# Narrow attentions of an eight-core transformer kernel: zeros behind the norm, a bank of its own for the second tile's queries, high halves ahead of copies, half of the bank copies on VectorE

## The chip, the cores and the metric

The kernel runs on the 8 cores of one Trainium2 chip. Two cores share one of four sequences, but each computes its whole attention by itself and nothing is exchanged. The metric is the device time in microseconds of the slowest core. A core has TensorE (matmuls, transposes, PE in the profile), VectorE (DVE), ScalarE (ACT), GpSimd (POOL) and SyncE (SP, issues DMAs), which run their own programs side by side and wait for one another by semaphores.

## The reference, cut to what matters

Four layers, each `x = x + attention(norm(x))` and `x = x + ffn(norm(x))`, on `(4, 256, 512)` float32. Layers 0 and 2 have a narrow attention: 32 query heads of 16 columns. Layer 0 has 8 key and value heads and rotates queries and keys; layer 2 has one key and value head, no rotation, and a bias by distance:

```python
q = (hidden_states @ Wq).reshape(b, s, NUM_HEADS, HEAD_DIM)
kv = hidden_states @ Wkv
k, v = (kv[..., :HEAD_DIM], kv[..., HEAD_DIM:])
scores = jnp.einsum('bqhd,bkd->bhqk', q, k) * scale
bias = slopes[:, None, None] * (pos[None, None, :] - pos[None, :, None])
scores = jnp.where(causal[None, None], scores + bias[None], -jnp.inf)
attn = jax.nn.softmax(scores, axis=-1)
out = jnp.einsum('bhqk,bkd->bqhd', attn, v).reshape(b, s, h)
return out @ Wo
```

## The kernel before

A core holds the 256 tokens of its sequence as two tiles of 128 (`BOTH` is tiles 0 and 1). The program is a row of stages (attention, feed-forward, four times); in each, every engine has its list of instructions written out by hand, in the order in which it runs them, and the order is only what the code says: there is no scheduler. A stage of an engine begins when `wait_passed` finds that the others have finished the stage before. Weights of the next stage are loaded by SyncE's queue while a stage runs.

`narrow_attention` (L1448 on) is called for layer 0 with `rope` true and for layer 2 with `rope` false. Its work is this:

- **Norm.** VectorE takes the statistics, ScalarE the reciprocal root, and VectorE writes the normalised tiles `xn` (L239, two `TENSOR_SCALAR`). TensorE runs eight matmul records on constants before them (`keep_warm`, L262), then transposes each tile of `xn` (L1906) into a bank; ScalarE copies tile 0 (L1790) and VectorE tile 1 (L1687) into `xT`.
- **Projections** (`project`, L1823): for each tile the keys and values into bank `summed1`, the queries into bank `summed0`. TensorE's order is keys 0, queries 0, keys 1, turning of keys 0, queries 1.
- **Halves.** For scores in float32 from faster matmul operands, queries and keys are split in a high half (rounded, made by ScalarE: `high_keys` L1742, `high_queries` L1754) and a low half (the rest, made by VectorE: `low_keys` L1645, `low_queries` L1657), laid side by side in `q_pad` and `k_pad`. In layer 2 both read the projection straight from its bank; in layer 0 they read the rotated copy in SBUF.
- **Turning in** (`turn_in`, L1842): TensorE transposes `q_pad` and `k_pad`, four 128 by 128 blocks to a bank, into two banks `turned0` and `turned1` in turn, and `take_turned` copies each bank into `qT` (L1563) or, in two pieces of 64 rows, `kT` (L1568). A bank can be filled again only when its last content is taken. A tile of queries has four banks, a tile of keys two in layer 0 and one in layer 2. The bank number is a use's place in the list `arrivals`, modulo 2. In layer 2 queries 0 go to banks 1, 0, 1, 0, keys 1 to bank 1, and queries 1 to banks 0, 1, 0, 1.
- **Who copies.** ScalarE copies all, but for those of `taken_by_vector`: queries of tile 1 in bank 1.
- **Loop** over 32 heads: `score` (L1858), `mask_scores` on VectorE (L1671), exponentials on ScalarE (L1769), scaling, transposes, products with the values, output projection (L1895).

`kT` has blocks that must be zero, and `v_pad` holds the values in a field of zeros. GpSimd writes the zeros (`weights.zero` L328, `memset` L1593). In layer 0 it first waits until both tiles of `xn` are written; in layer 2 it starts at once.

`Uses` keeps the semaphores of a bank that serves several uses in turn: `wait_free` (before TensorE fills it), `wait_full`, `wait_empty`.

## Time and profile before

| | |
|---|---|
| median of 3 runs | 652.68 us (651.79 to 652.85) |
| profiled execution | 657.17 us |
| its span, slowest core (core 2) | 654.7 us |
| spans of the eight cores | 637.0 to 654.7 us |
| PE busy | 588.1 us (90%) |
| DVE busy | 443.6 us (68%) |
| ACT busy | 385.9 us (59%) |
| POOL busy | 87.1 us (13%) |

The span is the time from the first to the last instruction of the slowest core; the execution is 2.5 us longer. The profiled execution lies 4.5 us above the median of the other runs. Busy time counts instructions in work, not waits. "Idle before" in a timeline row is how long the engine stood before it, and the name behind the arrow is what ended that. The granted clock is the share of TensorE's full clock (2.4 GHz) that it had in a stretch.

### The profile page before, as it was taken

To read this page: it belongs to the slowest core of one execution; us is meant where nothing else is said; L and a number is where in the kernel's file an instruction comes from. 1 tells how busy PE (TensorE), PEld (TensorE's weight loads), DVE (VectorE), ACT (ScalarE), POOL (GpSimd) and SP (SyncE) were. 2 spreads that over 40 slices of the span, in tenths; PEclk is the share of its full clock that TensorE was granted. 3 is DMA by queue.
4 is the path that set the end of the run, shared out by engine and by line. 5 is a ranking of instruction groups with operands and counts; after the bars stand their busy time and mean duration, and the time that the engine had idled before them with its cause. 6 is when DMAs were issued, how large, how long until landed. Compare 5 with 4: busy or idle time off the path is not lost. (4 is left out here: it accounts for less than half of the span.)

```text
span 654.7 us, 10947 instructions; the slowest of 8 cores (637.0 to 654.7 us)
## 1 busy us (share of the span) xinstructions
PE 588.1 (90%) x3510; PEld 488.6 (75%) x3510; DVE 443.6 (68%) x1379; ACT 385.9 (59%) x1176; POOL 87.1 (13%) x105
## 2 busy tenths in 40 slices
PE   4899999978999989989867999888999899999876
PEld 2589975767888878878755899647985578988753
DVE  1678744777678878788854654418873679989743
ACT  1588831376868769577533643228982468778540
POOL 4501002213231333222200000100000000000000
PEclk9868888877899999999997999988999999999989
DMA  7500009557599999975352910200004866451100
GB/s 193 178 2 2 2 2 291 155 145 191 133 239 208 298 295 287 273 174 129 66 129 75 323 53 1 61 13 2 2 2 135 347 228 240 162 225 65 66 1 16
DMA packets 26168, 88.46 MB, mean 135 GB/s; under 512 B 9104, under 2 KB 11280, under 8 KB 20736
## 3 DMA queue, kind: packets, MB, share of 16 engines
q0 software_dynamic: 5360, 40.37, 24.0%
q1 hardware_dynamic: 20752, 47.40, 22.2%
q8 instruction: 28, 0.46, 0.3%
q14 instruction: 28, 0.23, 0.1%
HBM read 87.50 MB, written 0.26 MB: 134 GB/s over the span
## 5 line engine op out<-in xcount | busy, mean ns | idle before, releaser
L1769 ACT ACTIVATE L_attn_probs<-L_attn_masked,L_attn_neg_max 128x128 f32<-128x128 f32 (+1 forms) x128 | 57.7, 458 | 1.2 <-DVE L_attn_neg_max L1671 1.1
L1883 PE MATMUL L_attn_heads_out<-L_attn_probsT,L_attn_v_pad 128*128 128x128 f32 x384 | 58.1, 294 | 0.0
L1883 PEld LDWEIGHTS L_attn_heads_out<-L_attn_probsT,L_attn_v_pad 128*128 128x128 f32 x384 | 53.1, 211 | 0.0
L172 PE MATMUL L_attn_summed<-L_attn_weights_w_in_high,L_attn_xT_high 128*128 128x256 f32 (+1 forms) x128 | 46.9, 367 | 1.1 <-DVE L_attn_xT_low L846 1.0
L1671 DVE CUSTOM_DVE_ANT_0 L_attn_masked<-L_attn_scores,mask 128x128 f32<-128x128 f32 (+1 forms) x128 | 40.6, 354 | 10.6 <-PE L_attn_scores L1858 10.5
L172 PE MATMUL L_attn_summed<-L_attn_weights_w_in_low,L_attn_xT_high 128*128 128x256 f32 (+1 forms) x128 | 44.6, 348 | 0.0
L172 PE MATMUL L_attn_summed<-L_attn_weights_w_in_high,L_attn_xT_low 128*128 128x256 f32 (+1 forms) x128 | 44.5, 348 | 0.0
L1779 ACT COPY L_attn_probsT<-L_attn_turned 128x384 f32<-128x384 f32 x64 | 30.4, 475 | 14.0 <-PE L_attn_turned L1867 12.0
L1680 DVE TENSOR_SCALAR L_attn_probs<-L_attn_probs,L_attn_r_total 128x128 f32<-128x128 f32 (+1 forms) x128 | 36.2, 325 | 2.3
L1858 PE MATMUL L_attn_scores<-L_attn_kT,L_attn_qT 128*128 128x128 f32 (+1 forms) x128 | 35.0, 358 | 2.6 <-DVE L_attn_neg_max L1671 2.3
L1867 PE MATMUL L_attn_turned<-ident,L_attn_probs 128*128 128x128 f32 x192 | 35.5, 299 | 0.2
L1382 PE MATMUL L_attn_heads<-L_attn_weightsT,L_attn_v 128*128 128x128 f32 x192 | 27.2, 287 | 8.2 <-DVE L_attn_weightsT L1018 8.0
L1382 PEld LDWEIGHTS L_attn_heads<-L_attn_weightsT,L_attn_v 128*128 128x128 f32 x192 | 24.8, 199 | 12.5 <-DVE L_attn_weightsT L1018 11.8
L1999 POOL TENSOR_TENSOR X<-X,L_ffn_weights_b_out 128x512 f32<-128x512 f32 x3 | 3.9, 1317 | 221.2 <-DVE L_ffn_xn L239 221.2
L982 DVE CUSTOM_DVE_ANT_0 L_attn_masked<-L_attn_scores,L_attn_weights_mask 128x128 f32<-128x128 f32 x64 | 17.9, 322 | 22.8 <-PE L_attn_scores L1352 22.3
L172 PE MATMUL L_attn_summed<-_attn_weights_w_out_high,L_attn_outT 128*128 128x512 f32 x64 | 28.3, 442 | 3.1 <-DMA L_attn_weights_w_out_low<-in_L_attn_w_o 3.1
L1364 PE MATMUL L_attn_scores<-L_attn_qf,attn_weights_first_whole 128*128 128x128 f32 x192 | 26.1, 284 | 3.7 <-ACT attn_weights_first_whole L1177 3.7
L1364 PEld LDWEIGHTS L_attn_scores<-L_attn_qf,attn_weights_first_whole 128*128 128x128 f32 x192 | 24.3, 196 | 5.6 <-ACT attn_weights_first_whole L1177 4.7
L1191 ACT ACTIVATE L_attn_probs<-L_attn_masked,L_attn_neg_max 128x128 f32<-128x128 f32 x64 | 26.6, 426 | 3.1 <-DVE L_attn_neg_max L982 2.2
L172 PEld LDWEIGHTS L_attn_summed<-L_attn_weights_w_in_high,L_attn_xT_high 128*128 128x128 f32 x128 | 25.6, 200 | 3.8 <-issue 1.2
L1177 ACT ACTIVATE attn_weights_first_whole<-L_attn_key_log,L_attn_R 128x32 f32<-128x32 f32 (+2 forms) x96 | 28.1, 374 | 0.0
L172 PEld LDWEIGHTS L_attn_summed<-L_attn_weights_w_in_high,L_attn_xT_low 128*128 128x128 f32 x128 | 25.5, 199 | 2.9
(293 smaller groups left out, 1736.8 us busy)
## 6 DMA issues: line engine op xcount, KB each, us to landing
L_attn_weights_w_in_high<-in_L_attn_w_in POOLq DMA_DIRECT2D x8, 1536.0 KB, 13.7
L_attn_weights_w_in<-in_L_attn_w_in SPq DMA_DIRECT2D x8, 1536.0 KB, 8.5
L_attn_weights_w_in_low<-in_L_attn_w_in POOLq DMA_DIRECT2D x7, 1536.0 KB, 11.9
_attn_weights_w_out_high<-in_L_attn_w_o POOLq DMA_DIRECT2D x8, 1024.0 KB, 10.2
L_attn_weights_w_out_low<-in_L_attn_w_o POOLq DMA_DIRECT2D x8, 1024.0 KB, 9.9
L_attn_weights_w_out<-in_L_attn_w_o SPq DMA_DIRECT2D x8, 1024.0 KB, 9.7
L_ffn_weights_w<-in_L_ffn_w SPq DMA_DIRECT2D x3, 1024.0 KB, 9.7
L_ffn_weights_w_in<-in_L_ffn_gate_w SPq DMA_DIRECT2D x1, 2752.0 KB, 24.5
```

What stands on the lines that cost most here:

```text
L172: last = nc.tensor.matmul(out, a, b, start=start and n == 0, stop=stop and n == len(pairs) - 1)
L1177: nc.scalar.activation(kf[n][:, i, 0:cols], key_log[:, key0:key0 + cols], ACT.Exp, bias=R[:, block0 + i:block0 + i + 1]).then_inc(kf_ready, 1)
L1191: nc.scalar.activation(probs[:, k, SEEN[t]], masked[:, k, SEEN[t]], ACT.Exp, bias=neg_max[:, h, t:t + 1], scale=-1.0, accum_out=total[:, h ...
L1364: last = nc.tensor.matmul(k.tile[:, i * P:(i + 1) * P], kf[n][:, i, :], qf[:, :, at:at + BLK], start=True, stop=True)
L1382: last = nc.tensor.matmul(heads[t][:, h * P:(h + 1) * P], v[:, u % 2, key, :], weightsT[:, h % 2, j * P:(j + 1) * P], start=(key == 0), st ...
L1671: nc.vector.tensor_tensor_reduce(masked[:, h % KEPT, SPAN[t]], scores[k][:, SPAN[t]], core.mask[:, SPAN[t]], 1.0, 3e38, ALU.add, ALU.min, ...
L1680: nc.vector.tensor_scalar(probs[:, h % KEPT, SPAN[t]], probs[:, h % KEPT, SPAN[t]], r_total[:, h, t:t + 1], None, ALU.mult).then_inc(probs ...
L1769: nc.scalar.activation(probs[:, k, SPAN[t]], masked[:, k, SPAN[t]], ACT.Exp, bias=neg_max[:, h, t:t + 1], scale=-1.0, accum_out=total[:, h ...
L1779: nc.scalar.copy(probsT[:, h % KEPT, :], bank.tile[:, 0:SCORE_COLS]).then_inc(bank.emptied, 1)
L1858: last = nc.tensor.matmul(scores[h % 2][:, SPAN[t]], qT[:, g, t * P:(t + 1) * P], kT[:, s, kg, 0:(t + 1) * P], start=True, stop=True)
L1867: last = nc.tensor.transpose(bank.tile[:, j * P:(j + 1) * P], probs[:, h % KEPT, j * P:(j + 1) * P], ident[:, :])
L1883: last = nc.tensor.matmul(heads_out[quarter % 2][:, t * P:(t + 1) * P], values, probsT[:, h % KEPT, block_at:block_at + P], start=(at == 0 ...
```

## The change

In layer 2 (`rope` false), four edits:

1. GpSimd waits for both tiles of `xn` before it writes zeros, as it does in layer 0.
2. The queries of tile 1 are projected into the bank `scores1`, which is not used before the second head's scores. `queries_in[t]` names the bank of a tile's queries, and all that waited for `summed[0]` waits for that.
3. ScalarE makes the high halves of queries 1 before it copies banks of queries 0.
4. VectorE takes all banks number 1 of queries 0, keys 1 and queries 1, ScalarE those numbered 0. VectorE's new copies stand behind its low halves of queries 1.

In layer 0, VectorE also takes the second bank of keys 1, between the second rotation and the low halves of queries 1; the rest is as before.

```diff
@@ Uses
-    def __init__(self, layer, name, uses):
-        self.tile = layer.bank(name)
+    def __init__(self, layer, name, uses, tile=None):
+        self.tile = layer.bank(name) if tile is None else tile
@@ narrow_attention
-        summed = [Uses(L, "summed0", [("q", t) for t in BOTH] + [("wo",)]),
+        summed = [Uses(L, "summed0", [("q", t) for t in BOTH if rope or t == 0] + [("wo",)]),
                   Uses(L, "summed1", [("kv", t) for t in BOTH] + [("wo",)])]
         scores = [L.bank(f"scores{k}") for k in range(2)]
+        queries_in = [summed[0], summed[0] if rope else Uses(L, "second", [("q", 1)], scores[1])]
...
-            return use[:2] == ("q", 1) and bank_of[use] == 1
+            return bank_of[use] == 1 and (use[1] == 1 or not rope and use[0] == "q")
@@ gpsimd
             core.wait_passed(pool, number - 1)
+            pool.wait_ge(ln.xn_ready, ln.before + TPS)
             if rope:
-                pool.wait_ge(ln.xn_ready, ln.before + TPS)
                 pool.wait_ge(padded, 32)
@@ vector
-                    .then_inc(split_ready[QUERIES] if rope else summed[0].emptied, 1)
+                    .then_inc(split_ready[QUERIES] if rope else queries_in[t].emptied, 1)
...
                 rotate(1, QUERIES, 1, 2)
+                dve.wait_ge(zeroed, SLOTS)
+                for use in uses("k", 1):
+                    if taken_by_vector(use):
+                        take_turned(dve, nc.vector.tensor_copy, use)
                 low_queries(1, 0, 2)
                 low_queries(1, 1, 2)
             else:
                 for t in BOTH:
                     low_keys(t)
                     low_queries(t)
-            dve.wait_ge(zeroed, SLOTS)
+                dve.wait_ge(zeroed, SLOTS)
+                for use in uses("q", 0) + uses("k", 1):
+                    if taken_by_vector(use):
+                        take_turned(dve, nc.vector.tensor_copy, use)
@@ scalar
             high_keys(1)
-            take_all("q", 0)
-            for part in range(2 if rope else 1):
-                high_queries(1, part, 2 if rope else 1)
+            if rope:
+                take_all("q", 0)
+                for part in range(2):
+                    high_queries(1, part, 2)
+            else:
+                high_queries(1)
+                take_all("q", 0)
@@ tensor, project
-                summed[k].wait_free(pe, ("q", "kv")[k], t)
+                bank = (queries_in[t], summed[1])[k]
+                bank.wait_free(pe, ("q", "kv")[k], t)
@@ tensor, turn_in
-                    summed[0].wait_empty(pe, "q", t)
+                    queries_in[t].wait_empty(pe, "q", t)
```

ScalarE, entry of layer 2's attention, before (`L_attn_summed` and `L_attn_scores` are banks, `kT` and `qT` the turned keys and queries):

```order
L1568 CAST L_attn_kT<-L_attn_turned 64x128 x2
L1742 CAST L_attn_weights_k_pad<-L_attn_summed 128x2x16 x2
L1563 CAST L_attn_qT<-L_attn_turned 128x4x128 x4
L1754 ACTIVATE L_attn_weights_q_pad<-L_attn_summed 128x32x16 x2
L1568 CAST L_attn_kT<-L_attn_turned 64x128 x2
L1563 CAST L_attn_qT<-L_attn_turned 128x4x128 x2
```

and now:

```order
L1570 CAST L_attn_kT<-L_attn_turned 64x128 x2
L1751 CAST L_attn_weights_k_pad<-L_attn_summed 128x2x16 x2
L1763 ACTIVATE L_attn_weights_q_pad<-L_attn_scores 128x32x16 x2
L1565 CAST L_attn_qT<-L_attn_turned 128x4x128 x4
L1778 ACTIVATE L_attn_probs,L_attn_total<-L_attn_masked,L_attn_neg_max 128x128
```

The high halves have moved ahead of the copies and read the other bank; the copies of keys 1 and two of the query copies are gone from ScalarE (the four that are left are two banks of each tile).

VectorE at the same place, before:

```order
L1645 TENSOR_TENSOR L_attn_weights_k_pad<-L_attn_summed,L_attn_weights_k_pad 128x2x16
L1650 COPY L_attn_v_pad<-L_attn_summed 128x8x16
L1657 SCALAR_TENSOR_TENSOR L_attn_weights_q_pad<-L_attn_summed,L_attn_weights_q_pad 128x32x16
L1563 CAST L_attn_qT<-L_attn_turned 128x4x128
L1671 ISA L_attn_masked,L_attn_neg_max<-L_attn_scores,mask 128x128
```

and now:

```order
L1647 TENSOR_TENSOR L_attn_weights_k_pad<-L_attn_summed,L_attn_weights_k_pad 128x2x16
L1652 COPY L_attn_v_pad<-L_attn_summed 128x8x16
L1659 SCALAR_TENSOR_TENSOR L_attn_weights_q_pad<-L_attn_scores,L_attn_weights_q_pad 128x32x16
L1565 CAST L_attn_qT<-L_attn_turned 128x4x128 x2
L1570 CAST L_attn_kT<-L_attn_turned 64x128 x2
L1565 CAST L_attn_qT<-L_attn_turned 128x4x128
L1673 ISA L_attn_masked,L_attn_neg_max<-L_attn_scores,mask 128x128
```

Two copies of queries 0 and the two of keys 1 stand behind the low halves of queries 1 and ahead of the first copy of queries 1.

## Rows read from the trace of the kernel before

**Rows 1.** Cores: span and mean granted TensorE clock of each

```profile
core 0: 644.0 us, clock 0.963
...
core 2: 654.7 us, clock 0.929
```

**Rows 2.** Timeline, core 2, norm of layer 2's attention: start, us, what [idle before]

```profile
420.22 0.67 POOL L328 MEMSET L_attn_kT<- 64x256 f32 x2 [84.19 <-DVEq L2306]
...
420.94 2.02 POOL L1593 MEMSET L_attn_v_pad<- 128x2304 f32 x1
...
421.63 2.07 DVE L239 TENSOR_SCALAR L_attn_xn<-X,moments,L_attn_rstd 128x512 f32<-128x512 f32 x2 [0.68 <-ACT L_attn_rstd L249]
...
423.30 1.11 PE L1906 MATMUL L_attn_turned<-ident,L_attn_xn 128*128 128x128 f32 x8 [1.53 <-DVE L_attn_xn L239]
```

**Rows 3.** The same timeline, first tile's values and second tile's query projection

```profile
427.22 0.29 DVE L1650 COPY L_attn_v_pad<-L_attn_summed 128x128 f32<-128x128 f32 x1
...
433.86 0.69 DVE L1657 SCALAR_TENSOR_TENSOR L_attn_weights_q_pad<-L_attn_summed,L_attn_weights_q_pad 128x512 f32<-128x512 f32 x1 [6.35 <-ACT L_attn_weights_q_pad L1754]
...
434.61 3.70 PE L1823 MATMUL L_attn_summed<-L_attn_weights_w_qkv,L_attn_xT 128*128 128x512 f32 x8 [1.00 <-DVE L_attn_weights_q_pad L1657]
```

**Rows 4.** The same timeline, second tile's queries up to the first scores

```profile
441.15 1.09 ACT L1754 ACTIVATE L_attn_weights_q_pad<-L_attn_summed 128x512 fp32r<-128x512 f32 x2
...
442.27 0.69 DVE L1657 SCALAR_TENSOR_TENSOR L_attn_weights_q_pad<-L_attn_summed,L_attn_weights_q_pad 128x512 f32<-128x512 f32 x1 [7.12 <-ACT L_attn_weights_q_pad L1754]
...
443.02 1.09 PE L1842 MATMUL L_attn_turned<-ident,L_attn_weights_q_pad 128*128 128x128 f32 x8 [1.81 <-DVE L_attn_weights_q_pad L1657]
...
443.71 0.58 ACT L1563 CAST L_attn_qT<-L_attn_turned 128x512 fp32r<-128x512 f32 x1 [1.07 <-PE L_attn_turned L1842]
...
444.44 0.47 PE L1858 MATMUL L_attn_scores<-L_attn_kT,L_attn_qT 128*128 128x128 f32 x2 [0.33 <-ACT L_attn_qT L1563]
```

**Rows 5.** TensorE lines (ns min/median/max, first to last start): cores 0, 0, 2, 7

```profile
L1906 PE MATMUL L_attn_turned<-ident,L_attn_xn x8: 272/272/328, 412.5 to 413.4; 128*128 128x128 f32 x8
...
L1823 PE MATMUL L_attn_summed<-L_attn_weights_w_qkv,L_attn_xT x32: 193/434/697, 413.9 to 423.6; 128*128 128x32 f32 x16, 128*128 128x512 f32 x16
...
L1823 PE MATMUL L_attn_summed<-L_attn_weights_w_qkv,L_attn_xT x32: 193/497/1201, 424.7 to 437.7; 128*128 128x32 f32 x16, 128*128 128x512 f32 x16
...
L262 PE MATMUL L_attn_turned<-mask,ident x8: 487/806/847, 419.8 to 423.8; 128*128 128x384 f32 x8
```

**Rows 6.** Timeline, core 2, entry of layer 0's attention

```profile
9.44 1.00 DVE L239 TENSOR_SCALAR L_attn_xn<-X,moments,L_attn_rstd 128x512 f32<-128x512 f32 x2 [2.67 <-ACT L_attn_rstd L249]
...
14.12 0.69 DVE L1687 COPY L_attn_xT<-L_attn_turned 128x512 f32<-128x512 f32 x1 [3.68 <-PE L_attn_turned L1906]
...
14.21 7.79 POOL L1593 MEMSET L_attn_v_pad<- 128x9216 f32 x1
...
29.71 1.25 PE L1842 MATMUL L_attn_turned<-ident,L_attn_weights_k_pad 128*128 128x128 f32 x8 [0.24 <-ACT L_attn_qT L1563]
...
30.75 0.42 DVE L1657 SCALAR_TENSOR_TENSOR L_attn_weights_q_pad<-L_attn_rotated,L_attn_weights_q_pad 128x256 f32<-128x256 f32 x1 [0.19 <-ACT L_attn_weights_q_pad L1754]
...
31.22 2.35 ACT L1568 CAST L_attn_kT<-L_attn_turned 64x512 fp32r<-64x512 f32 x4
...
32.52 2.28 PE L1842 MATMUL L_attn_turned<-ident,L_attn_weights_q_pad 128*128 128x128 f32 x8 [1.57 <-ACT L_attn_kT L1568]
```

**Rows 7.** Windows of core 2: us, busy of PE, PEld, DVE, ACT, POOL, granted clock, DMA

```profile
427.00:428.00 1.00, 1.00 (x2) 0.34 (x1) 0.41 (x2) 0.00 (x0) 0.00 (x0) 0.50 0.00 0
...
432.00:433.00 1.00, 1.00 (x8) 0.70 (x6) 0.00 (x0) 0.25 (x1) 0.00 (x0) 1.00 0.00 0
```

**Rows 8.** Output projections of layer 0's attention on cores 0 and 2; window of core 2

```profile
L1895 PE MATMUL L_attn_summed<-L_attn_weights_w_o,L_attn_outT x16: 592/592/697, 58.1 to 89.3; 128*128 128x512 f32 x16
...
L1895 PE MATMUL L_attn_summed<-L_attn_weights_w_o,L_attn_outT x16: 698/698/813, 57.7 to 95.0; 128*128 128x512 f32 x16
...
44.00:46.00 2.00, 2.00 (x17) 2.00 (x17) 1.77 (x11) 1.89 (x7) 0.00 (x0) 0.81 0.00 0
```

More of the change, by code:

```diff
@@ L1546, in sources @@
                 return (x.rearrange("p (h d) -> p h d", d=HD) for x in (rotated[:, t, 0:QN], rotated[:, t, QN:NR]))
-            return (summed[0].tile.rearrange("p (h d) -> p h d", d=HD),
+            return (queries_in[t].tile.rearrange("p (h d) -> p h d", d=HD),
                     summed[1].tile[:, 0:HD].rearrange("p (h d) -> p h d", d=HD))
@@ L1751, in high_queries @@
                 else:
-                    summed[0].wait_full(act, "q", t)
+                    queries_in[t].wait_full(act, "q", t)
                 for copy in (0, 1):
@@ L1820, in project @@
                 at, n = ((0, QN), (QN, QKV - QN))[k]
-                summed[k].wait_free(pe, ("q", "kv")[k], t)
+                bank = (queries_in[t], summed[1])[k]
+                bank.wait_free(pe, ("q", "kv")[k], t)
                 for c in range(C):
-                    last = nc.tensor.matmul(summed[k].tile[:, 0:n], ln.xT[:, c, t * P:(t + 1) * P],
+                    last = nc.tensor.matmul(bank.tile[:, 0:n], ln.xT[:, c, t * P:(t + 1) * P],
                                             w_qkv[:, c, at:at + n], start=(c == 0), stop=(c == C - 1))
-                last.then_inc(summed[k].filled, 1)
+                last.then_inc(bank.filled, 1)
             def turn_in(use):
```

## Prediction

> **What bounds the kernel now.** I read the cores first. The eight cores share no data while they run, and the time is that of the slowest. Core 2 ends last with 654.7 us at a mean granted clock of 0.929; core 0 has 644.0 us at 0.963, and the other six lie from 637.0 to 653.6 us [rows 1]. So an edit counts if it shortens what each core does in series, and the TensorE clock that a core gets moves it by microseconds too. The other two views are the timeline and the windows of the stretch that is edited: the entry of the narrow attention of layer 2 (412 to 446 us), and of layer 0 (8 to 38 us). In an entry the engines work one after another, so their busy shares over the span say nothing here; one has to see who starts when.
>
> The timeline of layer 2's entry shows three stops of TensorE, each with a name behind it. First, the norm: VectorE takes 2.07 us for two normalisations while GpSimd zeroes v_pad for 2.02 us, and the transposes start only behind the first of them, after 1.53 us of idle; the same pair in layer 0, where the zeros wait for the norm, takes 1.00 us [rows 2, 6]. Second, the projection of the second tile's queries starts 1.00 us after TensorE is free, since it writes the bank from which ScalarE and then VectorE (0.69 us) still read the first tile [rows 3]. Third, ScalarE makes the high halves of those queries only behind four copies of query banks: the projection ends at 438.31 (start 434.61 plus 3.70), the high halves start at 441.15, and TensorE stands 1.81 us before the next transposes. The first scores start at 444.44, 6.13 us after the projection's end [rows 4].
>
> **The change part by part, layer 2.**
>
> (A) Zeros wait for the norm. In the pair of 2.07 us the second normalisation is plain work; without the memsets beside them I take the pair at layer 0's 1.00 us. That is 1.07 us [rows 2, 6], all of it on the path, since transposes, the copies of xT and the projections follow each other. On core 7 it is less: there the warming products in front are twice as long (median 806 ns against 486 on most cores) and the last of them starts at 423.8 us [rows 5], only 0.3 us ahead of the transposes; TensorE itself would be free only some 0.3 to 0.5 us earlier. Ends of this term: 0.5 and 1.07; I take 1.07, since core 2 has the form of six cores of eight. What hides the memsets in the new place: they start when both normalisations are done, about 422.65 us, take 0.67 and 2.02 us [rows 2] and end at 425.4. Their first user, VectorE's copy of the values behind the first key projection, stood at 427.22 [rows 3] and comes 1.07 us earlier, at 426.15. So 0.7 us of cover is left on core 2; on a core at the high clock it is about nothing, but that VectorE waits 0.1 us there costs nothing, as it then idles until the queries arrive. Does the memset slow what VectorE does beside it now? In layer 0 VectorE's copy of xT out of a bank takes 0.69 us beside the 7.79 us memset of v_pad [rows 6], and an instruction as wide out of a bank in layer 2, with no memset about, takes 0.69 us as well [rows 3]. The Trainium skill, SBUF — State Buffer, section "SBUF: two separate sides", says that the port pair shared by VectorE and GpSimd is an exclusive lock: who starts first has it for the whole instruction and the other fully blocks. The trace agrees: the pair ends at 423.70 us, 0.74 us behind the end of the memset, hardly more than the 0.5 us of one normalisation. By that rule a memset that starts later could block a later VectorE instruction as a whole, which would take back up to 2.02 us; the copy of 0.69 us in layer 0 speaks against it.
>
> (B) A bank of its own. Behind the key transposes nothing holds back the second query projection but its own bank, which is free. TensorE's idle of 1.00 us goes [rows 3]. Between 0.9 and 1.0; I take 1.0. The scores that use this bank later come behind the transposes, which wait for the low halves anyway.
>
> (C) High halves ahead of the copies, and half of the banks on VectorE. Counted from the projection's end E, with durations from rows 4. High halves E to E+1.13; low halves on VectorE (0.69) to E+1.85. Only then does VectorE take the first bank of queries, since in its program the copies stand behind both low halves: at 0.69 us a copy it is free at E+2.55. TensorE needs that for the third query bank (four transposes, 0.65 us until their reader can start), ready at E+3.25; the fourth is ready at E+3.8. VectorE copies the third until E+3.95, and TensorE then turns the keys, one transpose where a bank of queries has four, which VectorE has copied by about E+4.9. ScalarE copies the fourth (0.59) until E+4.4, TensorE turns the first bank of the second tile until E+5.1, ScalarE copies it until E+5.7, and the first scores start at E+5.75. Before: E+6.13. So this gives 0.4 us, not the 1.09 + 0.69 of the work that is pulled ahead: VectorE's first copy is now what is late. Ends: 0.0 (eight handovers each 0.05 us longer) and 1.1 (the 1.81 us stop gone, less the 0.69 us of VectorE's first copy).
>
> Layer 2 together: 1.07 + 1.0 + 0.4 = 2.5 us.
>
> **(D) Layer 0** has only one edit that acts: VectorE takes the second bank of second-tile keys, two copies, ahead of its low halves. Before, ScalarE did four such copies (2.35 us from 31.22), and TensorE's transposes of the second tile's queries waited for the first two, until 32.52 [rows 6]. Now the keys are turned at 30.96, VectorE copies until 32.35 (two at 0.69, as a bank of queries costs it), and its low halves of 0.42 us, which were done at 31.17, end at 32.8. The first transposes start 0.3 us later, but the second four no longer wait for ScalarE (its four copies ended at 33.57), so the first scores come at about the old time. I take 0.1 us; ends -0.3 and +0.4.
>
> (E) The clock. During layer 2's projections core 2 was granted half of the clock (0.50, that is 1.2 GHz) in the window 427 to 428 us, after the 1.53 us stop for the norm, and 1.00 (2.4 GHz) again in 432 to 433 [rows 7]. From the first transposes to the last projection's matmul it needed 14.4 us (423.3 to 437.7), core 0 11.1 us (412.5 to 423.6) [rows 2, 5]: 3.3 us. Its longest matmul there has 1201 ns, core 0's 697. Four of the eight cores have the 1201. The change takes 1.07 of the 1.53 us of idle away, and I expect that fewer cores fall. Reckoned like this, two of the four lost 3.3 us and two 1.6: 9.8 us over eight cores, 1.2 in the mean. Ends 0 and 3.3; I take 1.0.
>
> **The sum.** 2.5 + 0.1 + 1.0 = 3.6 us. The profiled execution took 657.17 us (span 654.7), 4.5 us above the median of the runs, and would take 653.6. From the median of 652.68 it gives **649.1 us**, 0.55% less. About 0.2% (1.3 us) is what a measurement of this kernel can tell from no change.
>
> **The rivals.**
>
> 1. The clock stays high through every core's projections. For it: the fall on core 2 comes right behind a stop of TensorE that mostly goes. Against: the third stop (1.81 us) stays in another form, since TensorE idles from about E+1.0 to E+2.6. Then (E) lies between 9.8 / 6 = 1.6 us, the mean of the six slower cores, and the 3.3 of core 2; at 2.1 it is 2.6 + 2.1 = 4.7 us, so 648.0 us. The Trainium skill, TensorE: Matmul & The Clock Gate, Part 1, says that the default state is the slow one and that activity releases it; the half clock right behind the stop agrees with it.
>
> 2. The clock falls at the head of the loop instead. The idle of about 1.6 us between the second and third query bank is new in this place (before, the 1.81 us stood further back). A core that drops there pays in the loop, where TensorE is full. Then (E) is zero and about 1 us of the rest goes: 652.7 - 1.6 = 651.1 us.
>
> 3. The change is done but gives only its first part: the second projection ends 1 us earlier, yet ScalarE and VectorE are what the entry waits for, and (C) comes out at minus 1 by VectorE's queue of low halves, copies, keys. Then 652.7 - 1.1 = 651.6 us.
>
> 4. Slower: TensorE, closer packed, is cut to 0.81 in layer 2's attention as it is in layer 0's on six cores. Place: the loop over heads. Price: from the first to the last output projection layer 0's attention takes 31.2 us on core 0 and 37.3 on core 2, where a window shows 0.81 [rows 8]; so 6.1 us, and 652.7 - 2.6 + 6.1 = 656.2 us. It decides as soon as it hits the slowest core once. Against it: the cores reach layer 2 far apart (412.5 us on core 0, 423.3 on core 2), core 2 shows 1.00 at 432 us [rows 7], and the change moves all cores alike. The Trainium skill, same page, Part 1, puts a cut to 13/16 on a die where a third core starts dense matmuls; the 0.81 of layer 0 agrees.
>
> **How the numbers follow.** Forecast 0.45, rival 1 0.25, rival 2 0.17, rival 3 0.09, rival 4 0.04. Faster than 0.2%: the forecast and rival 1 whole, nearly all of rival 2 (1.6 us) and a third of rival 3 (1.1 us, just below the bound): 0.90. Same: 0.07. Slower: 0.03. The range goes from 646.6 (rival 1 with (C) at 1.1 and (E) at 2.8) to 651.4 (rival 2); outside are rivals 3 and 4 in the main and the far side of rival 1.
>
> **What would show it.** Right: in layer 2 the pair of normalisations at 1.0 to 1.1 us; no idle ahead of the second query projection; the first scores 5.5 to 6.0 us behind its end; 1.4 us less than before from the first transposes to those scores on a core at full clock; and in layer 0 a first score within 0.4 us of where it was. A pair of normalisations still at 2.07 us, a VectorE copy beside the memset at far more than 0.69, or a granted clock of 0.5 during the projections on four cores again would each break a step. It is wrong as a whole if layer 2's entry is not at least 2 us shorter on a core that is at the high clock before and after.

## The result, and the profile after

The changed kernel takes 649.13 us (median of 21 runs, the kernel before beside it 652.71): a ratio of 0.9955, 95% interval 0.9938 to 0.9972. That is 3.6 us less by the medians and 2.9 by the ratio, 1.8 to 4.0 by the interval; 649.1 was forecast. The profiled execution took 649.24 us. In some executions the cores of one die (0 to 3, or 4 to 7) get a lower clock than the others and the time is longer: the ratios leave these executions out, the medians don't, and the profiled one of the changed kernel is of this kind (mean clock 0.943 to 0.953 on cores 0 to 3, 0.960 to 0.972 on the others).

Cores of the changed kernel:

```profile
core 0: 639.7 us, clock 0.948
...
core 3: 647.5 us, clock 0.948
```

The slowest core's span is 7.2 us below the one in [rows 1], more than the runs differ by. Part of it isn't the change's: six of the cores before were granted 0.81 in layer 0's loop [rows 8], none here. But cores 0 to 3 of the changed kernel were granted 0.81 in other stages, for 87 to 89 us in all. A window of core 0 (columns as in [rows 7]):

```profile
246.00:254.00 8.00, 7.66 (x48) 6.77 (x47) 6.91 (x15) 5.66 (x24) 1.21 (x2) 0.81 1.04 270
```

In layer 2's attention no core of either profile shows 0.81. So I compare the edited stage. The timeline of core 0, norm of layer 2's attention up to the first scores:

```profile
406.90 1.00 DVE L239 TENSOR_SCALAR L_attn_xn<-X,moments,L_attn_rstd 128x512 f32<-128x512 f32 x2 [0.68 <-ACT L_attn_rstd L249]
...
407.50 1.11 PE L1920 MATMUL L_attn_turned<-ident,L_attn_xn 128*128 128x128 f32 x8 [0.46 <-DVE L_attn_xn L239]
...
408.66 0.69 DVE L1689 COPY L_attn_xT<-L_attn_turned 128x512 f32<-128x512 f32 x1 [0.75 <-PE L_attn_turned L1920]
408.78 2.02 POOL L1595 MEMSET L_attn_v_pad<- 128x2304 f32 x1
...
414.29 3.60 PE L1837 MATMUL L_attn_scores<-L_attn_weights_w_qkv,L_attn_xT 128*128 128x512 f32 x8
...
417.92 1.09 ACT L1763 ACTIVATE L_attn_weights_q_pad<-L_attn_scores 128x512 fp32r<-128x512 f32 x2 [2.54 <-PE L_attn_scores L1837]
...
419.04 0.69 DVE L1659 SCALAR_TENSOR_TENSOR L_attn_weights_q_pad<-L_attn_scores,L_attn_weights_q_pad 128x512 f32<-128x512 f32 x1 [3.04 <-ACT L_attn_weights_q_pad L1763]
419.65 0.68 DVE L1565 CAST L_attn_qT<-L_attn_turned 128x512 fp32r<-128x512 f32 x1
420.44 0.85 PEld L1856 LDWEIGHTS L_attn_turned<-ident,L_attn_weights_q_pad 128*128 128x128 f32 x8 [1.92 <-issue]
420.47 1.06 PE L1856 MATMUL L_attn_turned<-ident,L_attn_weights_q_pad 128*128 128x128 f32 x8 [1.72 <-DVE L_attn_qT L1565]
...
421.98 0.30 PE L1856 MATMUL L_attn_turned<-ident,L_attn_weights_k_pad 128*128 128x128 f32 x1 [0.44 <-DVE L_attn_qT L1565]
...
423.70 0.47 PE L1872 MATMUL L_attn_scores<-L_attn_kT,L_attn_qT 128*128 128x128 f32 x2
```

Against [rows 2]: the pair of normalisations takes 1.00 us and TensorE stops for 0.46 us. Against [rows 3]: the second query projection has no idle ahead of it. Against [rows 4]: the high halves start 0.03 us behind the projection's end (417.89), but TensorE then stops for 1.72 us, and the name behind that stop is VectorE's first copy. The scores start at 423.70, 5.81 us behind the end.

TensorE's lines for the projections, core 2 (columns as in [rows 5]):

```profile
L1837 PE MATMUL L_attn_summed<-L_attn_weights_w_qkv,L_attn_xT x24: 193/276/676, 410.1 to 415.2; 128*128 128x32 f32 x16, 128*128 128x512 f32 x8
...
L1837 PE MATMUL L_attn_scores<-L_attn_weights_w_qkv,L_attn_xT x8: 592/592/595, 415.5 to 418.5; 128*128 128x512 f32 x8
```

The longest matmul there has 676 ns, on this core and all others: no projection ran at half clock. What I had not looked at is the head of the loop. Windows of the kernel before, cores 0 and 2, then of the changed kernel, cores 0 and 1 (columns as in [rows 7]):

```profile
432.00:434.00 2.00, 1.07 (x5) 0.77 (x4) 1.32 (x6) 1.25 (x6) 0.00 (x0) 0.50 0.00 0
...
449.00:451.00 2.00, 1.95 (x9) 1.57 (x9) 1.96 (x13) 2.00 (x9) 0.00 (x0) 0.50 0.00 0
```

```profile
425.00:427.00 2.00, 0.85 (x7) 0.63 (x5) 1.66 (x8) 1.86 (x8) 0.00 (x0) 1.00 0.00 0
...
432.00:434.00 2.00, 1.96 (x13) 1.76 (x11) 1.00 (x6) 1.08 (x4) 0.00 (x0) 0.72 0.00 0
```

Before, core 0, my core at full clock, stood at 0.50 (1.2 GHz) from about its first scores on; in windows of 1 us all eight cores did so for a while within the first 11 us of the loop. In the changed kernel two do, cores 1 and 4.

The table below gives layer 2's attention in lengths between starts that the lines view shows (as in [rows 5]), means of the eight cores: first warming product, first transpose of `xn`, last projection matmul, first scores, first warming product of the feed-forward. That view gives starts to 0.1 us, so differences of some 0.05 us in the table mean nothing. "Half" counts the cores whose projections hold matmuls of about 1.2 us. Times of single executions scatter too much to rank these kernels (the changed one went from 641 to 656 us when it was measured again), so a time stands only where there were 8 runs or more.

| kernel | to transposes | projections (half) | to scores | loop | stage | time, ratio |
|---|---|---|---|---|---|---|
| before | 4.36 | 12.33 (4) | 6.81 | 52.85 | 76.35 | |
| changed | 3.56 | 9.75 (0) | 6.46 | 51.83 | 71.60 | 649.13, 0.9938 to 0.9972 |
| changed, again | 3.95 | 9.75 (0) | 6.43 | 51.41 | 71.54 | 651.36, 0.9824 to 0.9934 |
| edit 1 alone | 3.85 | 11.01 (0) | 7.13 | 52.84 | 74.83 | |
| edit 2 alone | 4.37 | 11.26 (5) | 6.86 | 53.07 | 75.57 | |
| edit 3 alone | 4.36 | 12.96 (5) | 5.60 | 52.02 | 74.95 | |
| edit 4, reordered | 4.38 | 12.72 (5) | 6.96 | 52.74 | 76.80 | |
| changed less edit 1 | 4.34 | 10.84 (3) | 6.66 | 52.61 | 74.45 | |
| changed less edit 4 | 3.70 | 9.76 (0) | 5.61 | 51.93 | 71.00 | 648.27, 0.9849 to 0.9962 |
| first copy early | 3.84 | 9.75 (0) | 5.20 | 52.36 | 71.15 | 649.82, 0.9805 to 0.9942 |
| same, head warmed | 3.81 | 9.76 (0) | 5.20 | 51.36 | 70.14 | 647.29, 0.9859 to 0.9959 |
| less edit 4, head warmed | 3.56 | 9.76 (0) | 5.61 | 51.30 | 70.24 | |
| before, more warming | 4.35 | 11.06 (0) | 6.74 | 52.77 | 74.93 | |

The stage is 4.75 us shorter in the mean of this one pair of profiles: 0.80 + 2.58 + 0.35 + 1.02.

### The profile page after: what moved, and what is told of

The parts are those of the page before. It is cut to its first block and busy times, and to the rows that moved or that the text cites. A ratio compares the mean times of both kernels' runs of the same rounds, so it can differ in the third digit from the quotient of the medians.

```text
span 647.5 us, 10948 instructions; the slowest of 8 cores (630.8 to 647.5 us)
## 1 busy us (share of the span) xinstructions
PE 579.9 (90%) x3510; PEld 484.2 (75%) x3510; DVE 444.8 (69%) x1385; ACT 382.0 (59%) x1170; POOL 87.0 (13%) x105
## 5 line engine op out<-in xcount | busy, mean ns | idle before, releaser
L1897 PE MATMUL L_attn_heads_out<-L_attn_probsT,L_attn_v_pad 128*128 128x128 f32 x384 | 53.3, 277 | 0.0
L1897 PEld LDWEIGHTS L_attn_heads_out<-L_attn_probsT,L_attn_v_pad 128*128 128x128 f32 x384 | 48.2, 194 | 0.0
L1872 PE MATMUL L_attn_scores<-L_attn_kT,L_attn_qT 128*128 128x128 f32 (+1 forms) x128 | 33.0, 340 | 2.6 <-DVE L_attn_neg_max L1673 2.3
L1881 PE MATMUL L_attn_turned<-ident,L_attn_probs 128*128 128x128 f32 x192 | 32.6, 279 | 0.9 <-DVE L_attn_probs L1682 0.7
L172 PEld LDWEIGHTS L_attn_summed<-L_attn_weights_w_in_low,L_attn_xT_high 128*128 128x128 f32 x128 | 26.5, 207 | 2.1
```

The lines of the kernel that those rows point to most:

```text
L172: last = nc.tensor.matmul(out, a, b, start=start and n == 0, stop=stop and n == len(pairs) - 1)
L1872: last = nc.tensor.matmul(scores[h % 2][:, SPAN[t]], qT[:, g, t * P:(t + 1) * P], kT[:, s, kg, 0:(t + 1) * P], start=True, stop=True)
L1881: last = nc.tensor.transpose(bank.tile[:, j * P:(j + 1) * P], probs[:, h % KEPT, j * P:(j + 1) * P], ident[:, :])
L1897: last = nc.tensor.matmul(heads_out[quarter % 2][:, t * P:(t + 1) * P], values, probsT[:, h % KEPT, block_at:block_at + P], start=(at == 0 ...
```

## The experiments

**Edit 1 alone**, the zeros behind the norm:

```diff
-            if rope:
-                pool.wait_ge(ln.xn_ready, ln.before + TPS)
+            pool.wait_ge(ln.xn_ready, ln.before + TPS)
+            if rope:
                 pool.wait_ge(padded, 32)
```

> The kernel before, with the first edit alone: GpSimd waits for both tiles of xn in layer 2 too. Theory (the zeros hold up the norm, and the stop behind it lets the clock fall): from the first warming product to the first transposes of xn in layer 2 3.3 us instead of 4.4 on the cores whose warming products run at the high clock, 4.3 on the others; both normalisations 0.53 to 0.55 us; the projections need 11.1 us on all cores, none at half clock, where before four of eight needed 12.7 to 14.4; the rest of the stage as before (6.7 us to the first scores, 52 to 54 us from there). Rival (the long normalisation is the operation itself): still 1.62 us, nothing moves. Rival (the clock falls by chance, not by the stop): the normalisation is short, but some four cores are at half clock in the projections again.

Both normalisations take 0.54 us each. Four cores need 3.3 us to the transposes instead of 4.4; on the other four the warming products run at half clock and are what ends last, so nothing is gained there. All eight projections take 11.0 us: none is at half clock, where four were. The clock then fell later, just ahead of the scores (7.13 against 6.81).

The cores whose warming products run at half clock tell something about the stop too. On core 3 of the kernel before they last 4.46 us instead of 2.84, and the transposes follow with no idle:

```profile
413.32 4.46 PE L262 MATMUL L_attn_turned<-mask,ident 128*128 128x384 f32 x8
...
417.69 1.11 PE L1906 MATMUL L_attn_turned<-ident,L_attn_xn 128*128 128x128 f32 x8
```

Such a core never fell in the projections. Over the eight cores of all 14 profiles of this case, 25 of the 34 cores with a stop of 1.53 us ahead of the transposes had projections at half clock; none of the 32 with a stop of 0.46 us, of the 8 with 0.24 (below), or of the 38 with none. How many cores start a stage with slow warming products differs from execution to execution (none to five), and with it the mean of edit 1: 3.56 us to the transposes in the first profile of the changed kernel, 3.95 in the second.

**The changed kernel less edit 1**, the reverse diff:

> The changed kernel without its first edit: in layer 2 the zeros start at once. Theory: the first normalisation takes 1.62 us again and from the first warming product to the transposes it is 4.4 us on all cores; three to five of eight cores are at half clock in the projections and need 11.4 to 13.2 us, the others 9.8; 6.4 us on to the first scores. The stage is 1.0 us longer on every core that kept the clock and up to 3.4 us more on the others. Rival (the own bank alone keeps TensorE busy enough): all eight at 9.8 us.

VectorE's norm on core 0 (ns, min/median/max):

```profile
L239 DVE TENSOR_SCALAR L_attn_xn<-X,moments,L_attn_rstd x2: 528/1072/1617, 411.4 to 413.0; 128x512 f32<-128x512 f32 x2
```

and TensorE's projections on core 1:

```profile
L1837 PE MATMUL L_attn_summed<-L_attn_weights_w_qkv,L_attn_xT x24: 193/401/1201, 408.3 to 416.8; 128*128 128x32 f32 x16, 128*128 128x512 f32 x8
```

One normalisation of the two takes 1617 ns and the other 528: they are not slowed throughout, only the one that begins during the memset is held up. It ends 0.3 us behind the end that is recorded for the memset (in [rows 2] 421.63 + 1.62 against 420.94 + 2.02), less than the 0.53 of its own work, so either it isn't held to the very end or that end is recorded late. Three cores have the 1201 ns again. The stage is 2.85 us longer than that of the changed kernel (74.45 - 71.60), of which 0.8 is the norm and the rest goes with the clock: 1.1 in the projections, 0.2 and 0.8 behind them.

**Edit 2 alone**, the bank of its own:

```diff
+        queries_in = [summed[0], summed[0] if rope else Uses(L, "second", [("q", 1)], scores[1])]
@@ project
-                summed[k].wait_free(pe, ("q", "kv")[k], t)
+                bank = (queries_in[t], summed[1])[k]
+                bank.wait_free(pe, ("q", "kv")[k], t)
```

> The kernel before, with the second edit alone: a bank of its own for the second tile's queries in layer 2. Theory: from the transposes of xn to the last projection 9.8 to 10.1 us on a core at the high clock instead of 11.1, and the norm as before (4.4 us). Four of eight cores or so still fall to half clock in the projections. From the last projection to the first scores 6.7 us as before, or up to 0.3 more if ScalarE, which takes the keys and halves of the first tile, is then late. Rival (ScalarE and VectorE bound the entry): the projection ends 1.0 to 1.3 us earlier, but the first scores don't come earlier: 7.7 us from the one to the other.

On its three cores at full clock the projections take 9.8 us against 11.1 of such cores before: 1.3. But five cores are at half clock there (four before), so the mean gives 1.1, and behind the projections nothing is gained.

**Edit 3 alone**, high halves of queries 1 ahead of the copies of queries 0:

```diff
-            take_all("q", 0)
-            for part in range(2 if rope else 1):
-                high_queries(1, part, 2 if rope else 1)
+            if rope:
...
+            else:
+                high_queries(1)
+                take_all("q", 0)
```

> The kernel before, with the third edit alone: ScalarE makes the high halves of queries 1 ahead of its copies of queries 0 in layer 2. Theory (VectorE's copies are what the changed kernel waits for; ScalarE's alone would do worse): all four copies of queries 0 wait 1.1 us more, TensorE's transposes of the third bank with them; the first scores come 6.6 to 6.9 us behind the last projection, no gain against 6.7. Rival (the order of the halves is what counts): 5.6 us.

Timeline of core 1, at full clock:

```profile
412.41 3.70 PE L1827 MATMUL L_attn_summed<-L_attn_weights_w_qkv,L_attn_xT 128*128 128x512 f32 x8 [1.00 <-DVE L_attn_weights_q_pad L1657]
416.15 1.09 ACT L1754 ACTIVATE L_attn_weights_q_pad<-L_attn_summed 128x512 fp32r<-128x512 f32 x2 [3.81 <-PE L_attn_summed L1827]
417.12 1.08 ACT L1563 CAST L_attn_qT<-L_attn_turned 128x512 fp32r<-128x512 f32 x2
417.26 0.69 DVE L1657 SCALAR_TENSOR_TENSOR L_attn_weights_q_pad<-L_attn_summed,L_attn_weights_q_pad 128x512 f32<-128x512 f32 x1 [4.31 <-ACT L_attn_weights_q_pad L1754]
417.85 1.12 PE L1846 MATMUL L_attn_turned<-ident,L_attn_weights_q_pad 128*128 128x128 f32 x8 [0.87 <-ACT L_attn_qT L1563]
...
421.13 0.47 PE L1862 MATMUL L_attn_scores<-L_attn_kT,L_attn_qT 128*128 128x128 f32 x2 [0.24 <-ACT L_attn_qT L1563]
```

My theory fell here and its rival held. ScalarE starts the first copy at 417.12, while VectorE still makes the low halves, so the two run side by side: TensorE stops 0.87 us ahead of the third bank of queries 0 (1.72 in the changed kernel) and no longer 1.82 ahead of queries 1, and the scores start 5.02 us behind the projection's end (416.11), on all eight cores alike (5.6 from its last matmul). That is 1.1 us. A second part comes behind the scores: on the three cores at full clock throughout, the loop takes 51.3 us, against 52.4 on cores 0 and 1 before.

**Edit 4**, VectorE's half of the copies. In the order of the change, but with ScalarE's old order, the two engines would wait for each other for good, so edit 4 was not tried literally alone: here VectorE's copies but the last stand ahead of its low halves.

```diff
+                mine = [use for use in uses("q", 0) + uses("k", 1) if taken_by_vector(use)]
+                for use in mine[:-1]:
+                    take_turned(dve, nc.vector.tensor_copy, use)
+                low_queries(1)
+                take_turned(dve, nc.vector.tensor_copy, mine[-1])
```

> The kernel before, with the fourth edit alone in layer 2, and VectorE's copies of queries 0 and keys 1 but the last placed ahead of its low halves of queries 1 (behind them they would wait for each other for ever while ScalarE copies first). Theory: the copies of queries 0 overlap in pairs, so ScalarE is free 1 us earlier for the high halves: the first scores 5.4 to 5.9 us behind the last projection instead of 6.7. Rival (the chain of halves is the bound, the copies are cover): 6.4 to 6.7.

Nothing is gained: 6.8 us at the least to the scores, where 6.7 was. ScalarE has two copies of queries 0 less, but between the two that are left it stands 0.98 us, until VectorE has emptied the other bank and TensorE has filled the next. So on core 0 its high halves start 2.96 us behind the projection's end (429.26 against 426.30), where it was 2.84 before (427.01 against 424.17), and TensorE waits for them as before. **The changed kernel less edit 4** shows what it is worth behind edit 3:

```diff
-            return bank_of[use] == 1 and (use[1] == 1 or not rope and use[0] == "q")
+            return bank_of[use] == 1 and use[1] == 1 and (rope or use[0] == "q")
```

> The changed kernel without its fourth edit in layer 2: ScalarE copies all banks of queries 0 and keys 1 again, behind the high halves. Theory (from the third edit alone, which gave 5.6 us from the last projection to the first scores against 6.4 in the changed kernel: VectorE's copies, queued behind its low halves, cost 0.8 us): 9.8 us from the transposes of xn to the last projection, 5.6 us on to the first scores, 66.7 us from the transposes to the feed-forward's warming products on a core at the high clock, against 67.5 in the changed kernel; the time 0.8 us below the changed kernel's, so some 4.4 below the kernel before. Rival (with the projection ahead of time ScalarE alone falls behind, and VectorE's help is needed): 6.4 us or more to the first scores, 67.5 or more for the stage.

The scores come 5.6 us behind the last projection matmul on all cores, against 6.4 with edit 4. So edit 4 costs 0.8 us there. Six cores give most of it back: their clock falls in the fifth microsecond of the loop (1.7 us of granted clock lost by windows of 1 us), and the loop takes 52.1 to 52.2 us, 51.3 on the two others.

**First copy early.** If VectorE's place for its first copy is at fault, that copy ahead of the low halves mends it:

```diff
+                take_turned(dve, nc.vector.tensor_copy, mine[0])
+                low_queries(1)
+                for use in mine[1:]:
+                    take_turned(dve, nc.vector.tensor_copy, use)
```

> The changed kernel, with VectorE's first copy of queries 0 in layer 2 ahead of its low halves of queries 1, so it lies in the 1.1 us in which VectorE waits for ScalarE's high halves. Theory (the late first copy is what the entry waits for): from the last projection to the first scores 5.2 to 5.6 us instead of 6.4, the stage 66.3 to 66.9 us from the transposes instead of 67.5. Rival (VectorE's slower copies in general, 0.69 against 0.59 us, and the turn of two banks are the bound): 6.1 us or more.

It does: 5.2 us on all eight, 1.2 less than the change. The loop gives 0.8 to 1.2 back on all eight (52.2 to 52.5 us, where 51.35 is the time at full clock). Timeline of core 0, third and fourth head's scores, and the window behind them:

```profile
427.57 0.49 PE L1874 MATMUL L_attn_scores<-L_attn_kT,L_attn_qT 128*128 128x128 f32 x2
...
429.21 0.47 PE L1874 MATMUL L_attn_scores<-L_attn_kT,L_attn_qT 128*128 128x128 f32 x2 [1.15 <-DVE L_attn_neg_max L1673]
...
431.00:433.00 2.00, 2.00 (x9) 1.79 (x10) 1.93 (x13) 2.00 (x9) 0.00 (x0) 0.50 0.00 0
```

TensorE waits 1.15 us for VectorE's second masking and is then at half clock. **The same with that stop filled** by two warming products on constants, into the second bank of the heads' outputs, which is cleared later:

```diff
+            if not rope:
+                ln.keep_warm(heads_out[1], 2)
             for t in BOTH:
```

> The changed kernel with VectorE's first copy ahead of its low halves, and with two warming products on TensorE in layer 2 behind the third head's scores, where it stood 1.15 us for VectorE's second mask; they go to the bank of the second quarter's head outputs, which is cleared later. Theory (all eight cores of the early-copy kernel lost 1.7 us of TensorE's clock from the fifth microsecond of the loop on, behind that stop): 5.2 us from the last projection to the first scores, no core at half clock at the head of the loop, 51.3 us from the first scores to the feed-forward's warming products, so 66.3 us from the norm's transposes instead of 67.3, and a time about 1.2 us below the changed kernel's. Rival (the loop's first heads are bound by VectorE, and TensorE's clock there is cover): 52.3 us and 67.3 us again, at full clock.

```profile
433.92 1.45 PE L262 MATMUL L_attn_heads_out<-mask,ident 128*128 128x384 f32 x4
435.23 0.47 PE L1874 MATMUL L_attn_scores<-L_attn_kT,L_attn_qT 128*128 128x128 f32 x2
...
437.00:439.00 2.00, 1.81 (x12) 1.38 (x13) 1.93 (x13) 2.00 (x9) 0.00 (x0) 1.00 0.00 0
```

From the projections to 24 us into the loop the clock stays at 1.00 on all eight cores, and the loop takes 51.3 to 51.4 us on each. From transposes to feed-forward it is 66.3 to 66.4 us, the shortest of all; the changed kernel has 67.5 to 67.6 on six cores, 69.5 and 69.7 on the two that fell. **Less edit 4, with the same filling**, one run:

> The changed kernel without VectorE's new copies in layer 2, with the same two warming products behind the third head's scores. Theory: 5.6 us to the first scores, no core at half clock there, 51.3 us on, 66.7 us in all on every core (before, two of eight cores had that and six 67.5). Rival (six cores fell by what comes before): four or more cores at 67.4 again.

66.6 to 66.7 us on all eight: the loop is cured there as well. **The changed kernel again**, measured beside the last two:

> The changed kernel as it is, beside the others on the same chip: from layer 2's norm transposes to the feed-forward's warming products 67.5 us on cores that keep the clock, 69.5 on those that lose it at the end of the entry; 0.9938 to 0.9972 of the time before.

67.5 us on seven cores, 68.2 on one, whose clock fell. By time the best version and the change can't be told apart there (intervals in the table); by the stage it is 1.2 us shorter.

**More warming in the kernel before**, six products for four ahead of layer 2's transposes, tests what lets the clock fall in the projections:

```diff
-            ln.keep_warm(turned[0].tile)
+            ln.keep_warm(turned[0].tile, 4 if rope else 6)
```

> The kernel before, with six warming products instead of four ahead of layer 2's norm transposes, so TensorE is busy for 1.2 of the 1.5 us in which it waited for the norm; nothing else moves. Theory (the stop for the norm lets the clock fall): from the first warming product to the transposes 4.4 us as before, and the projections need 11.1 us on all eight cores, none at half clock. Rival (the clock falls by chance or by what comes earlier): three or more cores of eight need 12.7 us or more again.

Core 2:

```profile
407.35 4.13 PE L262 MATMUL L_attn_turned<-mask,ident 128*128 128x384 f32 x12
...
411.73 1.11 PE L1906 MATMUL L_attn_turned<-ident,L_attn_xn 128*128 128x128 f32 x8 [0.24 <-DVE L_attn_xn L239]
...
431.00:433.00 2.00, 1.43 (x7) 1.14 (x5) 0.96 (x4) 1.26 (x6) 0.00 (x0) 0.50 0.00 0
```

The norm is as long as ever, but TensorE stops 0.24 us instead of 1.53, and all eight projections run at full clock. So the stop is what lets it fall, not the length of the norm. It is one execution, but without the added products three to five of eight cores fell in each of the six profiles that have the long norm. Seven cores then fell at the head of the loop.

**Layer 0's edit alone:**

```diff
-            return use[:2] == ("q", 1) and bank_of[use] == 1
+            return bank_of[use] == 1 and (use[:2] == ("q", 1) or rope and use[:2] == ("k", 1))
@@ vector, behind the second rotation
+                for use in uses("k", 1):
+                    if taken_by_vector(use):
+                        take_turned(dve, nc.vector.tensor_copy, use)
```

> The kernel before, with only layer 0's edit: VectorE takes the second bank of keys 1 ahead of its low halves. Theory: from the last projection to the first scores in layer 0 9.1 us instead of 9.2 at the high clock, within 0.3 either way, and the stage no shorter by more than 0.4 us. Rival (ScalarE's four key copies were the bound): 8.4 us, and the stage 0.8 us shorter. Layer 2 as before.

First scores 0.4 us earlier in the mean (8.82 us behind the last projection matmul, 9.21 with the old code in the profile of edit 1), between the theory's 0.1 and the rival's 0.8. Nothing is left of it at the end: 75.50 us from the first transposes to the feed-forward, 75.55 with the old code. But 0.26 us of the difference lies in the projections (12.54 against 12.28), which this edit doesn't touch, and 0.08 in the loop; with one execution of each it can't be said whether the edit's 0.4 us lasts.

## Why the prediction was right, and where it was not

**(A), 1.07 us.** The mechanism is right: one normalisation of the two is held up by the memset beside it, and nothing else. The size holds on six cores (4.4 to 3.3 us); on the two whose warming products ran at half clock it is nothing, where I had 0.5. Mean 0.80. VectorE's copy of 0.69 us beside the moved memset was not slowed, as I took from layer 0. "The trace agrees" went too far, though: if the pair were held until the memset's recorded end, it would end 1.00 us behind it, not 0.74. And I gave the rule for every VectorE instruction, which layer 0 refutes. There, on core 0 of the kernel before, low halves with both inputs in SBUF take 0.42 us in the middle of the memset, as they do after it:

```profile
13.92 7.79 POOL L1593 MEMSET L_attn_v_pad<- 128x9216 f32 x1
15.26 0.69 DVE L1687 COPY L_attn_xT<-L_attn_turned 128x512 f32<-128x512 f32 x1 [5.11 <-PE L_attn_turned L1906]
...
19.84 0.42 DVE L1645 TENSOR_TENSOR L_attn_weights_k_pad<-L_attn_rotated,L_attn_weights_k_pad 128x256 f32<-128x256 f32 x1 [0.83 <-ACT L_attn_weights_k_pad L1742]
...
28.26 0.42 DVE L1645 TENSOR_TENSOR L_attn_weights_k_pad<-L_attn_rotated,L_attn_weights_k_pad 128x256 f32<-128x256 f32 x1 [1.51 <-ACT L_attn_weights_k_pad L1742]
```

The Trainium skill, SBUF — State Buffer, section "SBUF: two separate sides", puts under the lock a VectorE instruction in a two-port mode, or one with two SBUF inputs against a GpSimd instruction that reads SBUF. The trace agrees as to the low halves, since a memset reads nothing; in which mode the normalisation and the copy run is not shown here, only that the one took 1617 for 528 ns and the other its 0.69 us.

**(B), 1.0 us.** Measured 1.3 (11.1 to 9.8), in the bank alone and in the change. Besides the idle of 1.00 us, the projection now also starts while the turning of keys 0 is in work: on core 0 it starts 0.15 us behind the start of that (414.14 to 414.29), where it was 1.31 (419.16 to 420.47).

**(C), 0.4 us.** The sum came out (5.81 us behind E for 5.75, so 0.32 us less than before, and VectorE's first copy is what is late), but my reading of it as one gain hid two of opposite sign. Edit 3 alone gives 1.1 us before the scores; edit 4 takes 0.8 of it away. The stop ahead of the third query bank was computed, and not asked whether the edit that makes it is needed.

**(D), 0.1 us.** Nothing that can be seen in the stage. I read one low half of queries 1 where there are two: the second started at 31.35, so they were done at 31.77 and not at 31.17. The transposes of the second queries start 3.26 us behind those of the keys on core 2, where it was 2.81 [rows 6], 0.45 later for my 0.3; the first scores start 4.68 us behind the keys, where it was 4.75, so at about the old time:

```profile
28.45 1.25 PE L1856 MATMUL L_attn_turned<-ident,L_attn_weights_k_pad 128*128 128x128 f32 x8 [0.24 <-ACT L_attn_qT L1565]
...
31.71 1.51 PE L1856 MATMUL L_attn_turned<-ident,L_attn_weights_q_pad 128*128 128x128 f32 x8 [2.01 <-DVE L_attn_weights_q_pad L1659]
...
33.13 0.77 PE L1872 MATMUL L_attn_scores<-L_attn_kT,L_attn_qT 128*128 128x128 f32 x2
...
```

**(E), 1.0 us**, is the step that failed, in size and place. In the projections the clock gave 1.24 us in the mean (four cores at half to none; 12.33 - 11.1), near the 1.2 that stood there. But another 1.0 us came in the loop, which no term had: 52.4 us on cores 0 and 1 before, 51.3 to 51.4 on six cores after. I had taken core 0 for a core at full clock, from windows and lines of the projections only, and never read a window behind its first scores, where it stood at 0.50. The working of (E) hides a second thing: 9.8 us over eight cores is what all four slow cores lost, so 1.2 us in the mean is the price of curing all four, the same event as in rival 1, and not of "fewer cores".

**The rivals.** The first, the clock high through every core's projections, is what happened there. Its price of 2.1 us is near the 2.26 of both places, though it spoke of one of them. The second had the sign wrong: it feared a loss at the head of the loop, which the kernel before already had on all eight cores; in the changed kernel cores 1 and 4 still have it, and need 2 us more than the others. It lives on as something that can come back: edit 4 left out, or the first copy put early, and six or eight cores fall there. The third is refuted for the entry ((C) is not minus 1), the fourth did not occur: no core shows 0.81 in layer 2's attention. What the prediction says of a die with three busy cores fits the level of 0.81 but not its place: in the kernel before, cores 2 and 3 had it in layer 0's loop, and cores 0 and 1, of the same die, did not.

**The signs.** On core 0 the first scores come 1.58 us earlier behind the first transposes (1.4 was said), and the entry from the first warming product on is 2.65 us shorter (at least 2 was asked).

**The total.** The terms as measured make 4.75 us in the stage, the runs 3.6 by the medians (1.8 to 4.0 by the interval). Measured again, the same pair gives 4.3 to 11.5, and the two intervals don't meet. One thing that differs on record: averaged over cores and the executions behind the ratio, the changed kernel was granted 0.953 of the clock the first time and 0.973 the second (the kernel before 0.965 the second time), and only its first profile holds 0.81. Whether this is what made the first gain small is not shown. That the total met the forecast so closely is therefore in good part luck: what was missing in (E) is about as large as what the stage shows and the runs don't. Where the rest stays is open; the slowest core of eight decides the time, and which it is changes from run to run.

Open too is why a stop drops the clock on one core and not on another: with edit 4 left out, cores 0 and 1 show the same starts and the same stops (0.87, 0.28, 1.15 us), and only core 1 falls.

## What to carry to other kernels

Before costing a stop of TensorE, read the granted clock of every core over the whole stage, behind the stretch that is edited too: a core that looks untouched may be paying later. Cost each edit of a bundle by itself, in the new order of the others; one of them may be buying back what another gains. And where a short stop can't be removed, products on constants in it can keep the clock up: here they gave back 1.0 us behind a stop of 1.15.

## What the runs showed of the hardware

- Half clock came behind stops of TensorE of 1.15 to 1.8 us inside an otherwise busy stretch, not each time (ahead of the projections 25 of 34 cores with 1.53 us, none of 78 with 0.46 us or less), and closing one stop moved the fall to a later one: to just before the scores (edit 1 alone), to the loop (more warming). Closing the norm's and warming the loop's left no fall on any core from the projections to 24 us into the loop.
- 1.7 us of granted clock lost in the loop cost 0.7 to 1.3 us there, 3.4 us cost 1.0 on cores 0 and 1 before: TensorE doesn't bound the loop's head alone. In the projections, where it does, 3.4 us of granted clock lost cost 3.4 us (14.4 for 11.1).
- A normalisation by VectorE that began 0.7 us into a GpSimd memset took 1617 ns for 528. Beside another memset a VectorE instruction with two SBUF inputs kept its 0.42 us, and a copy out of a bank its 0.69 us.
